# The second layer's feed-forward over 512 tokens at once, with its inner weights streamed through one buffer

**Trace summary.** One profiled execution on the slowest core, in us unless ns is written; L12 is line 12 of the kernel. 1 busy time (PEld: TensorE's weight loads), 2 busy tenths in 40 slices (PEclk: granted clock), 3 DMA queues, 4 the chain that ended last, 5 costly groups with the idle time before them and its releaser, 6 DMA issues.

```text
span 2032.4 us, 46072 instructions
## 1 busy us (share of the span) xinstructions
PE 1898.3 (93%) x18777; PEld 1465.6 (72%) x18777; DVE 1373.5 (68%) x2606; ACT 931.0 (46%) x1322; POOL 521.3 (26%) x661
## 2 busy tenths in 40 slices
PE   7898999999999987687999999999999999999988
PEld 5565666566666654454878888888798788788887
DVE  4558586767768556567777677687676776776443
ACT  2465555656566552232344445434444444454321
POOL 1335342444435251110121112202202211121111
PEclk8799999999999997788999999999999999999999
DMA  6121212223331003003000000000000000000000
GB/s 179 39 52 40 68 35 62 64 52 64 86 70 30 13 4 134 12 1 119 2 7 25 5 3 25 7 5 21 7 7 20 6 25 1 7 15 7 9 6 7
DMA packets 153698, 67.99 MB, mean 33 GB/s; under 512 B 111929, under 2 KB 146705, under 8 KB 152849
## 3 DMA queue, kind: packets, MB, share of 16 engines
q1 hardware_dynamic: 152656, 65.01, 12.1%
q10 hardware_dynamic: 832, 0.01, 0.0%
HBM read 44.94 MB, written 20.03 MB: 32 GB/s over the span
## 4 chain that ended last, share of the span: by engine, by line
PE 80%; DVE 11%; ACT 5%; issue 2%; POOL 0%; SPq 0%; DMA 0%; DVEq 0%; ACTq 0%; POOLq 0%
PE ps L1983 30%; PE ps L1086 4%; PE ps L1946 3%; PE ps L1883 3%; PE ps L1138 3%; PE ps L991 3%; PE ps L1116 3%; PE ps L1912 3%; PE ps L1031 3%; PE ps L2020 3%; PE ps L1926 2%; PE ps L1049 2%; PE ps L1930 2%; ACT a_probs L871 2%; PE ps L1035 2%
## 5 line engine op out<-in xcount | busy, mean ns | idle before, releaser
L463 POOL TENSOR_SCALAR_AFFINE_SELECT a_probs<-a_probs 128x512 f32<-128x512 f32 (+1 forms) x224 | 167.6, 763 | 405.7 <-ACT a_probs L871 315.3
L1983 PE MATMUL ps<-b_acts,b_h1T 128*128 128x256 f32 x2048 | 264.0, 286 | 2.0 <-POOL b_acts L1591 1.1
L1983 PE MATMUL ps<-b_acts,b_h2T 128*128 128x256 f32 x2048 | 259.3, 285 | 1.4 <-DVE b_acts L1750 1.4
L1837 ACT ACTIVATE b_acts_exact<-ps,c_s 128x256 f32<-128x256 f32 x256 | 107.4, 470 | 333.3 <-PE ps L1983 333.2
L1983 PEld LDWEIGHTS ps<-b_acts,b_h2T 128*128 128x128 f32 x2048 | 248.8, 191 | 12.3 <-issue 9.0
L1983 PEld LDWEIGHTS ps<-b_acts,b_h1T 128*128 128x128 f32 x2048 | 250.3, 191 | 7.2 <-issue 3.2
L871 ACT ACTIVATE a_probs<-ps 128x2048 f32<-128x2048 f32 (+1 forms) x96 | 153.4, 1597 | 140.4 <-DVEq L721 124.5
L1801 ACT ACTIVATE b_work<-ps 128x2048 f32<-128x2048 f32 (+1 forms) x96 | 153.2, 1596 | 110.8 <-PE ps L1930 110.6
L1583 POOL TENSOR_SCALAR_AFFINE_SELECT b_work<-b_work 128x512 f32<-128x512 f32 x128 | 80.8, 644 | 466.5 <-ACT b_work L1801 466.5
L1660 DVE TENSOR_REDUCE b_maxima<-ps 128x4 f32<-128x2048 f32 (+3 forms) x128 | 187.9, 1488 | 3.3
L1749 DVE CAST b_acts<-b_acts_exact 128x512 fp32r<-128x512 f32 x128 | 58.2, 455 | 151.9 <-ACT b_acts_exact L1837 151.1
(11 more groups left out here) (244 smaller groups left out, 3861.0 us busy)
## 6 DMA issues: line engine op xcount, KB each, us to landing
a_raw_next<-in_L_ffn_h_w SPq DMA_DIRECT2D x512, 16.0 KB, 1.8
turned_h<-a_staged SPq DMA_DIRECT2D x32, 256.0 KB, 2.1
a_x<-in_L_attn_x SPq DMA_DIRECT2D x8, 512.0 KB, 4.2
x_mid<-a_x SPq DMA_DIRECT2D x16, 256.0 KB, 2.2
c_x<-x_mid SPq DMA_DIRECT2D x8, 512.0 KB, 4.5
b_h1T<-turned_h SPq DMA_DIRECT2D x1, 4096.0 KB, 16.1
b_h2T<-turned_h SPq DMA_DIRECT2D x1, 4096.0 KB, 13.4
...
```

The costliest lines, as they stand in the source:

```text
L463: return nc.gpsimd.affine_select(out=z, in_=z, compare_op=ALU.is_ge, fill=0.0, base=0, pattern=[[0, blocks_n], [1, cols]], channel_multipl ...
L1837: ins = nc.scalar.activation(dst[:, j], here[:, j * HALF:(j + 1) * HALF], ACT.Gelu, scale=s12[:, 2 + (name == "h2"), 2 * i + j:2 * i + j + 1])
L1983: ins = nc.tensor.matmul(dst, view(w[:, m, k]), view(src[:, k, i]), start=(k == 0 and i == 0), stop=(k == nk - 1 and i == 1))
```

**Starting point.**

| | before |
|---|---|
| median of 3 runs | 2031.86 us (2031.06 to 2034.08) |
| profiled execution's span | 2032.4 us |
| PE busy | 1898.3 us (93%), 18777 matmuls |
| weight loads (PEld) busy | 1465.6 us (72%) |
| VectorE / ScalarE / GpSimd busy | 1373.5 / 931.0 / 521.3 us |
| DMA | 67.99 MB, mean 33 GB/s |
| chain that ended last, by engine | PE 80%, DVE 11%, ACT 5% |

**Computes.**

```python
g  = gelu_tanh(tlin(x, w1_w, w1_s)) * tlin(x, w2_w, w2_s)    # 256 -> 1024
a  = gelu(tlin(g, h1_w, h1_s))                               # 1024 -> 1024
a  = gelu(tlin(a, h2_w, h2_s))                               # 1024 -> 1024
y  = tlin(a, w3_w, w3_s)                                     # 1024 -> 256
```

**Modification.** The halves are gone: every feed-forward step covers 512 tokens. An `up` step is now two, w1 into bank f0 and w2 into bank f1; an h1 or h2 step is one output block m of 128 features (16 matmuls of 512 columns, in two parts). The activations take twice the room (2 x 8192 elements per partition in place of 8192), and for that h1 and h2 no longer lie in SBUF together: one buffer of eight blocks, each 512 KB, holds h1; when h1's block m has been used h2's block m is loaded in its place, and after h2's the next batch's h1. The tanh is written where the gated product will lie. The orders BODY1, TURN and END are new, with TURN also for the end of the first layer.

```diff
-    h1T = sb("h1T", [P, NHID, NHID, P], F32R)
-    h2T = sb("h2T", [P, NHID, NHID, P], F32R)
+    hidden_w = sb("hidden_w", [P, NHID, NHID, P], F32R)
...
+    n_acts = NHID * 2 * S
-    acts = sb("acts", [P, 8192], F32R)
+    acts = sb("acts", [P, 2 * n_acts], F32R)
...
-    if name in ("up", "h1", "h2"):
-        return ("f0", "f1")[step[3] % 2]
-    if name == "last":
-        return "f0"
+    if name == "up":
+        return ("f0", "f1")[step[3]]
+    if name in ("h1", "h2", "last"):
+        return ("f0", "f1")[step[2] % 2]
...
+        def load_hidden(name, m):
+            sp.dma_start(hidden_w[:, m].bitcast(F32).rearrange("p k n -> p (k n)"), kept.turned[name][:, HID * m:HID * (m + 1)]).then_inc(hidden_in[m], 16)
...
+            elif name in ("h1", "h2") and step[3] and (name == "h1" or b + 1 < B):
+                u = fills[name, b, step[2], 0]
+                sp.wait_ge(filled[u.slot], u.full)
+                load_hidden("h2" if name == "h1" else "h1", step[2])
...
             elif name == "up":
-                half, i = step[2:]
-                nth = (b * 2 + half) * NHID + i
+                i, j = step[2:]
                 free = arrive(step)
                 here = room[slot_of(step)]
-                dve.wait_ge(th_ready, nth + 1)
-                z = th[i % 2]
-                if nth >= 2:
-                    dve.wait_ge(a_high, nth - 1)
-                link(nc.vector.scalar_tensor_tensor(z, z, 1.0, here[:, 0:HALF], ALU.add, ALU.mult))
-                link(nc.vector.scalar_tensor_tensor(z, here[:, HALF:S], s12[:, 1, i:i + 1], z, ALU.mult, ALU.mult))
-                dve.sem_inc(free, 1)
-                nc.vector.tensor_copy(act_a[:, i, 0], z).then_inc(a_high, 1)
+                z = exact_a[:, i]
+                if j == 0:
+                    dve.wait_ge(th_ready, b * NHID + i + 1)
+                    link(nc.vector.scalar_tensor_tensor(z, z, 1.0, here, ALU.add, ALU.mult))
+                    dve.sem_inc(free, 1)
+                else:
+                    link(nc.vector.scalar_tensor_tensor(z, here, s12[:, 1, i:i + 1], z, ALU.mult, ALU.mult))
+                    dve.sem_inc(free, 1)
+                    nc.vector.tensor_copy(act_a[:, i, 0], z).then_inc(a_high, 1)
...
-                for j in range(2):
-                    ins = nc.scalar.activation(dst[:, j], here[:, j * HALF:(j + 1) * HALF], ACT.Gelu,
-                                               scale=s12[:, 2 + (name == "h2"), 2 * i + j:2 * i + j + 1])
+                nc.scalar.activation((exact_a if name == "h2" else exact_b)[:, m], here, ACT.Gelu,
+                                     scale=s12[:, 2 + (name == "h2"), m:m + 1]).then_inc(gelu_ready, 1)
...
+            def gate_up(step):
+                b, i, j = step[1:]
+                here, full_sem = take(step)
+                for k in range(ND):
+                    if i + j == 0:
+                        pe.wait_ge(h2_ready, b * ND + k + 1)
+                    for part in range(2):
+                        ins = nc.tensor.matmul(here, view((w1T, w2T)[j][:, i, k]), view(h2r[:, k, part]),
+                                               start=(k + part == 0), stop=(k == ND - 1 and part == 1))
+                ins.then_inc(full_sem, 1)
+
+            def hidden(step):
+                name, b, m, part = step
+                here, full_sem = landing(step[:3] + (0,)) if part else take(step)
+                src = act_a if name == "h1" else act_b
+                if part == 0:
+                    pe.wait_ge(hidden_in[m], 16 * (2 * b + (1 if name == "h1" else 2)))
+                for k in range(4 * part, 4 * part + 4):
+                    if m == 0 and name == "h1":
+                        pe.wait_ge(a_ready, b * NHID + k + 1)
+                    elif m == 0:
+                        pe.wait_ge(h_split, b * 2 * NHID + k + 1)
                     for i in range(2):
-                        ins = nc.tensor.matmul(dst, view(w[:, m, k]), view(src[:, k, i]),
-                                               start=(k == 0 and i == 0), stop=(k == nk - 1 and i == 1))
-                return ins
...
+                        ins = nc.tensor.matmul(here, view(hidden_w[:, m, k]), view(src[:, k, i]), start=(k + i == 0), stop=(k == NHID - 1 and i == 1))
+                if part:
                     ins.then_inc(full_sem, 1)
```

More of the change, by code:

```diff
@@ L1240 @@
 TURN = """
[L1241 to L1252, removed]
@@ L1257 @@
[L1257 to L1264, removed]
+0:win.25.0 0:tq.27 0:lv.25.1 0:win.25.1 0:lin.26.0 0:lv.25.2 0:tk.27 0:wv.25.0 0:lin.26.1 0:lv.26.0 0:again.26 0:norm.7 0:lh.25 0:wm.27.0 0:rms.7
@@ new lines @@
+0:hT.7.0 0:lv.26.1 0:hT.7.1 0:fold.27 0:win.26.0 0:qk.7.0 0:wv.25.1 0:pair.27 0:qk.7.1 0:qk.7.2 0:lin.27.0 0:qk.7.3 0:wh.25 0:lv.26.2 0:win.26.1
+0:wv.26.0 0:again.27 0:tq.28 0:lin.27.1 0:r.5.0 0:tk.28 0:win.27.0 0:tq.29 0:tq.30 0:lv.27.0 0:wv.26.1 0:wm.28.0 0:tk.29 0:kk.5.0 0:tk.30 0:pair.28
+0:wh.26 0:lv.27.1 0:wv.27.0 0:win.27.1 0:fold.28 0:lh.26 0:wm.29.0 0:again.28 0:v.7.0 0:wv.27.1 0:lin.28.0 0:kk.5.1 0:fold.29 0:win.28.0 0:lv.27.2
+0:r.5.1 0:lin.28.1 0:tk.31 0:v.7.1 0:pair.29 0:wv.28.0 0:lv.28.0 0:tq.31 0:lin.29.0 0:last.5.0 0:lh.27 0:win.28.1 0:lv.28.1 0:lin.29.1 0:last.5.1
@@ new lines @@
+0:wm.30.0 0:turn.6.0 0:again.29 0:lv.28.2 0:fold.30 0:turn.6.2 0:pair.30 0:lh.28 0:wh.27 0:lv.29.0 0:wv.28.1 0:lin.30.0 0:turn.6.3 0:turn.6.1
+0:lv.29.1 0:wm.31.0 0:out.6.0 0:win.29.0 0:out.6.1 0:win.29.1 0:again.30 0:lv.29.2 0:lin.30.1 0:fold.31 0:lv.30.0 0:xg.7 0:wh.28 0:win.30.0 0:wv.29.0
+0:wv.29.1 0:xT.6.0 0:pair.31 0:lv.30.1 0:lh.29 0:again.31 0:win.30.1 0:lin.31.0 0:flag.0 0:xT.6.1 0:wv.30.0 0:lv.30.2 0:win.31.0 0:wh.29 0:wv.30.1
+0:lv.31.0 0:win.31.1 0:lin.31.1 0:lh.30 0:wv.31.0 0:lin.31.2 0:wh.30 0:wv.31.1 0:lv.31.1 0:lv.31.2 0:wh.31 0:lh.31 1:stats.0 1:norm.0 0:r.6.0 0:r.6.1
@@ new lines @@
+0:kk.6.0 1:hT.0 0:kk.6.1 1:proj.0.0 1:proj.0.1 1:proj.0.2 1:proj.0.3 0:last.6.0 1:tq.0.0 0:last.6.1 1:tk.0.0 0:turn.7.0 1:max.0.0.0 1:max.0.0.1
+1:tk.0.1 1:tq.0.1 1:max.0.0.2 1:max.0.1.0 0:turn.7.2 1:again.0.0 1:att.0.0.0 1:att.0.0.1 0:turn.7.3 0:turn.7.1 1:stats.1 1:values.0.0.0 1:att.0.0.2
+1:max.0.1.1 1:tk.0.2 1:values.0.0.1 1:values.0.0.2 1:tq.0.2 1:max.0.1.2 1:max.0.2.0 1:again.0.1 0:out.7.0 1:att.0.1.0 1:att.0.1.1 1:values.0.1.0
+1:heads.0.0 1:att.0.1.2 1:max.0.2.1 1:tk.0.3 1:tq.0.3 1:values.0.1.1 1:values.0.1.2 1:max.0.2.2 1:max.0.3.0 1:max.0.3.1 1:again.0.2 0:out.7.1
@@ new lines @@
+1:att.0.2.0 1:att.0.2.1 1:max.0.3.2 0:xT.7.0 0:xT.7.1 1:values.0.2.0 1:att.0.2.2 1:again.0.3 1:values.0.2.1 1:att.0.3.0 1:values.0.2.2 1:heads.0.1
+1:att.0.3.1 1:values.0.3.0 1:att.0.3.2 1:heads.0.2 1:values.0.3.1 1:values.0.3.2 1:norm.1 1:hT.1 1:heads.0.3 1:ga.0 0:kk.7.0 1:proj.1.0 1:turn.0.0
+1:proj.1.1 1:turn.0.1 1:proj.1.2 1:proj.1.3 0:kk.7.1 1:tq.1.0 1:out.0.0 1:tk.1.0 1:max.1.0.0 0:r.7.0 1:tk.1.1 1:max.1.0.1 0:r.7.1 1:max.1.0.2
+1:out.0.1 0:last.7.0 1:again.1.0 1:att.1.0.0 0:last.7.1 1:xT.0 1:values.1.0.0 1:split.0 1:tq.1.1 1:att.1.0.1 1:up.0.0.0 1:up.0.0.1 1:att.1.0.2
@@ L1269 @@
[L1269 to L1280, removed]
+1:ga.7 1:tk.7.2 1:max.7.1.2 1:tq.7.2 1:last.5.1.0 1:values.7.0.2 1:max.7.2.0 1:again.7.1 1:last.5.1.1 1:up.6.0.0 1:att.7.1.0 1:heads.7.0 1:up.6.0.1
@@ new lines @@
+1:att.7.3.1 1:values.7.3.0 1:h1.6.6.1 1:h1.6.7.0 1:h1.6.7.1 1:att.7.3.2 1:h2.6.0.0 1:h2.6.0.1 1:h2.6.1.0 1:h2.6.1.1 1:h2.6.2.0 1:heads.7.2 1:h2.6.2.1
+1:values.7.3.1 1:values.7.3.2 1:h2.6.3.0 1:heads.7.3 1:h2.6.3.1 1:turn.7.1 1:h2.6.4.0 1:h2.6.4.1 1:h2.6.5.0 1:h2.6.5.1 1:out.7.0 1:out.7.1 1:h2.6.6.0
+1:h2.6.6.1 1:h2.6.7.0 1:h2.6.7.1 1:xT.7 1:split.7 1:last.6.0.0 1:last.6.0.1 1:last.6.1.0 1:last.6.1.1 1:up.7.0.0 1:up.7.0.1 1:up.7.1.0 1:up.7.1.1
+1:up.7.2.0 1:up.7.2.1 1:up.7.3.0 1:up.7.3.1 1:up.7.4.0 1:up.7.4.1 1:up.7.5.0 1:up.7.5.1 1:up.7.6.0 1:up.7.6.1 1:up.7.7.0 1:up.7.7.1 1:h1.7.0.0
@@ L1281 @@
+1:h1.7.0.1 1:h1.7.1.0 1:h1.7.1.1 1:h1.7.2.0 1:h1.7.2.1 1:h1.7.3.0 1:h1.7.3.1 1:h1.7.4.0 1:h1.7.4.1 1:h1.7.5.0 1:h1.7.5.1 1:h1.7.6.0 1:h1.7.6.1
+1:h1.7.7.0 1:h1.7.7.1 1:h2.7.0.0 1:h2.7.0.1 1:h2.7.1.0 1:h2.7.1.1 1:h2.7.2.0 1:h2.7.2.1 1:h2.7.3.0 1:h2.7.3.1 1:h2.7.4.0 1:h2.7.4.1 1:h2.7.5.0
+1:h2.7.5.1 1:h2.7.6.0 1:h2.7.6.1 1:h2.7.7.0 1:h2.7.7.1 1:last.7.0.0 1:last.7.0.1 1:last.7.1.0 1:last.7.1.1
 """
@@ L1392, in fills_of @@
             continue
-        if layer == 1 and (name in ("split", "stats", "norm", "ga") or name in ("values", "last") and step[3] or name in ("h1", "h2") and step[4]):
+        if layer == 1 and (name in ("split", "stats", "norm", "ga") or name in ("values", "last", "h1", "h2") and step[3]):
             continue
@@ L1456, in second_layer @@
     turn_cos, turn_sin = (work[:, 2048 + 512 * i:2560 + 512 * i].rearrange("p (h d) -> p h d", d=HD) for i in range(2))
-    weights_in = {name: sem(f"{name}_loaded") for name in ("w1", "w2", "h1", "h2", "w3")}
+    weights_in = {name: sem(f"{name}_loaded") for name in ("w1", "w2", "w3")}
+    hidden_in = [sem(f"hidden_weights{m}_loaded") for m in range(NHID)]
```

(119 more changed lines are left out.)

57 lines of the change are left out of this document (29 added, 28 removed).

**After the run.** The kernel now needs 1.1% less time.

The kernel with the change takes 2010.74 us (median of 4 runs, 2006.95 to 2012.85), the kernel before 2032.97 us beside it: a ratio of 0.9888, with a 95% interval of 0.9874 to 0.9902. That is faster by 22 us. The forecast was 1980 us, with 1957 to 2006 us as its range; the direction is right, the size is not.

The account below looks back on a forecast made before the run. TensorE was taken to set the pace from 1100 to 1900 us. From 2031.9 us, less 50 for wider matmuls and 6 in the last pass, plus 4 for gate-up waits, came 1980 us, range 1957 to 2006.

Parts of the forecast that it names:

- TensorE's stream sets the pace from 1100 us on: From 1100 to 1900 us TensorE is busy 149.47 of 150 us, so whatever shortens its instruction stream there shortens the kernel.
- The gain of the wider matmuls: Feed-forward: 5120 matmuls of 256 columns become 2560 of 512, taken to save about 50 us.
- a fixed cost per matmul: Feed-forward matmuls: 13 ns is a cost per matmul, so a pair falls from 240 to 227 ns, saving 34 us.
- a pace set by the weight load: Feed-forward matmuls: 512 columns hide the weight load, a pair takes about 214 ns, saving 67 us; held a little likelier.
- 4 to 10 us in all: Gate-up steps: both banks are held for a tanh and two VectorE steps, costing this where attention does not fill the wait.
- perhaps 6 us: Last pass: one run through the phases in place of two saves this much.
- The 11 us of idle: Last pass, which has nothing beside it: 57.40 - 46.30 = 11 us of idle in its second half.
- No cost of the streamed blocks: Streamed weights: 8 MB a pass, two loads of 16.1 us in over 100 us, each asked for nearly a phase early.
- The first layer's new order: First layer: the new order of steps was counted as zero.

**Why the prediction was wrong.**

**The measured outcome and its main cause.** The kernel gained 22 us (2032.97 to 2010.74) where 52 were forecast. The cause of the gain is the wider matmul, and it gave about 25 us and not 50: issued as two of 256 columns again, with all else of the change kept, the kernel takes 2035.59 us, no better than before. The rest of the change paid for itself and no more, because the new steps made TensorE wait in the overlapped passes for VectorE's work on attention: with narrow matmuls a steady pass (the attention of one batch beside the feed-forward of the one before, in the middle of the second layer) takes 143.3 us in place of 140.7. So a steady pass became only 0.5 us shorter (140.7 to 140.2) where its matmuls became 4.3 us cheaper.

**That TensorE's stream sets the pace from 1100 us on, so that whatever shortens it shortens the kernel: right for the kernel before, no longer quite for the changed one.** Before, TensorE was idle 2.1 us in four passes of 562.9, and cutting VectorE's mask adds to a sixteenth of their columns left a pass at 140.65 us. After, it was idle 9.7 us in 560.9, and the same cut took 1.45 us from each pass.

**The gain of the wider matmuls, put at "about 50 us": the step that failed by most.** The prediction weighed two readings of a weight load every 120 ns: a fixed cost per matmul (34 us) and a pace set by the weight load (67 us), and took the middle. The trace decides for the first to the digit: 256 columns every 119.8 ns, 512 every 226.3, so 13.3 ns per pair saved and 34 us in all. That is 16 us of the error. The other 9 are saving that did not reach the kernel's time: the run with the matmuls split puts it at 24.9 us in all and 3.1 a steady pass rather than 4.3. TensorE's idle time hardly differs between the two widths (9.2 and 9.7 us in four passes). What does differ is the pause after a switch from attention to the feed-forward, 0.09 us before narrow matmuls and 0.12 before wide ones; at 32 such switches in a pass this is about 1 us, an estimate, and no run of its own tested it.

**"I put 4 to 10 us in all" for waits in the gate-up steps: the second step that failed.** The place was partly wrong and the size wholly. With the matmuls split, and TensorE's stream as long as before, the new steps cost 2.6 us in each steady pass, 10.2 in the four that were measured and 2.2 in the stretch behind them. In the changed kernel TensorE's waits in the four passes rose from 0.8 to 9.5 us, 5.6 us of them in front of attention's score matmuls, which need the banks of the attention scores that VectorE's search for the maxima still holds. The gate-up steps come in through their VectorE work, which stands in the same in-order list ahead of those maxima, more than by their own wait for a bank (0.4 us of the 9.5). The three largest waits are as long with the split matmuls (5.6, 2.3 and 0.7 us): they do not come from the matmuls being cheaper.

**That these waits belong to the order of the steps: shown.** The same steps in another order, in a kernel that also uses two idle banks in its last pass, brought a steady pass to 138.2 us and the waits of four passes from 9.5 to 1.7 us; and in that order the cut of VectorE's work changed a pass by 0.05 us. A first other order, from a model with other switching pauses, brought only 0.5 us a pass and nothing in all. Even the best order kept 2.5 of the 4.3 us.

**The last pass, "perhaps 6 us": right in size, though read from a row that held more.** From its first gate-up matmul to its last matmul it became 10.5 us shorter. With the matmuls split, 6.9 us of these remain, which are the waits that one run through the phases does not repeat. The 11 us of idle that the forecast started from held about 5.5 us behind the last matmul (2026.9 to 2032.4 us), which no order of steps could save. Letting its gate-up steps use two idle banks gave 4.9 us more.

**No cost of the streamed blocks: right.** With them loaded once, the kernel took 2009.80 us and four passes the same 560.90 us.

**The first layer's new order, "I count as zero": wrong by 3 to 6 us.** Alone in the kernel before it gave 3.5 us; taken out of the changed kernel it cost about 6.

The sum, with the terms that the split run separates, is 2033.0 - 24.9 + 2.6 = 2010.7 us. The forecast had 50 in place of 24.9, and for all the rest a gain of 2 in place of a cost of 2.6 (0.6 to 4.5 by its interval). That this rest came out near the forecast's is luck: 6.9 us won in the last pass, which were foreseen, and 3 to 6 in the first layer, counted as nothing, stand against the 12 lost in the overlapped passes, of which 4 were in the sum.
